# Two softmax attention layers in half-query steps, with masks taken out of the score matmuls

### Which function is being tuned?

```python
def _L2_attn_ref(x, wq, w_down, wk_up, wv_up, wo):
    ...
    H = N_HEAD                                   # 16
    D = E // H                                   # 8
    q = (x @ wq).reshape(B, T, H, D)
    lat = x @ w_down
    k = (lat @ wk_up).reshape(B, T, H, D)
    v = (lat @ wv_up).reshape(B, T, H, D)
    ...
    scale = 1.0 / jnp.sqrt(jnp.asarray(D, x.dtype))
    scores = jnp.einsum('bqhd,bkhd->bhqk', q, k) * scale
    pages = jnp.arange(T) // PAGE_SIZE           # PAGE_SIZE = 32
    allowed = pages[None, :] <= pages[:, None]
    scores = jnp.where(allowed[None, None], scores, jnp.finfo(scores.dtype).min)
    attn = jax.nn.softmax(scores, axis=-1)
    out = jnp.einsum('bhqk,bkhd->bqhd', attn, v).reshape(B, T, E)
    return out @ wo
```

### What was edited?

The work goes in eight steps, each four heads by half of the queries (512); a step's keys may start when its own maxima are set, and rows, keys and values of all steps form one order without slots. Rows have two score banks (four in the first step), keys two pairs of banks, sums two banks, one for each step in turn; the weights rotate through four rooms, and a step's sums are turned in the bank that they were added in. Row masks are no matmul any more: VectorE adds the mask and takes the maximum in one instruction. In the page layer the key mask becomes 32 more operand rows, built by GpSimd and brought in by DMA; the causal layer keeps its key mask matmul. Operands are stored and loaded by halves, each load in two.

```diff
--- before.py
+++ after.py
...
+STEPS = [(g, half) for g in range(NGROUPS - 1) for half in (0, 1)] + [(NGROUPS - 1, 1), (NGROUPS - 1, 0)]
...
+def row_units(half):
+
+    if half == 0:
+        return [(i, h, 0) for i in reversed(range(HALF_TILES)) for h in range(HG)]
+    return [(i, h + x, lo) for i in reversed(range(HALF_TILES, NTB)) for h in range(0, HG, 2) for lo in (0, GRP) for x in (0, 1)]
+
+
+def key_tiles(half):
+
...
+    row_items = []
+    for n, (_, half) in enumerate(STEPS):
+        units = [("row", n, u) for u in range(len(ROW_UNITS[half]))]
+        for k in range(LINKS):
+            if n:
+                units.insert(2 * k, ("link", n - 1, k))
+        if n:
+            units.insert(LINKS + TURN_AFTER, ("turn", n - 1, 0))
+        row_items += units
+    row_items += [("link", len(STEPS) - 1, k) for k in range(LINKS)] + [("turn", len(STEPS) - 1, 0)]
+    key_items = [("key", n, (t, pair)) for n, (_, half) in enumerate(STEPS) for t in range(len(KEY_TILES[half])) for pair in range(2)]
+    out, values, ends = [], [], []
...
+        if row_items:
+            what, n, u = row_items[0]
+            depth = 4 if n == 0 and what == "row" else 2
+            ready = min(banks) if depth == 4 else banks[used % 2]
+            if what == "turn":
+                ready = max(ready, split_done)
+            g, half = STEPS[n]
...
+                rows_set[n] = dve + 2500
...
+def store_parts(c, sp, parts, ops, heads, ready, pages_set):
+
+    ops.load_ones(sp, 0)
+    if ops.pages is not None:
+        sp.wait_ge(pages_set, 5)
+        ops.load_pages(sp, 0)
...
+            c.half_stores[half] += 16
+            store_half(sp, dram, part, half, grp(parts[part][:, o, :], half)).then_inc(c.half_stored[half], 16)
+        if n == 2:
+            sp.wait_ge(c.half_stored[0], c.half_stores[0])
+            ops.load(sp, 0, 0)
...
+                nc.gpsimd.memset(of_query, 1.0).then_inc(s_pages, 1)
+                nc.gpsimd.memset(of_key, MASKED).then_inc(s_pages, 1)
+                pool.wait_ge(s_pages, 2)
+                nc.gpsimd.affine_select(of_query, of_query, pattern=[[1, SEQ]], compare_op=ALU.is_ge, fill=0.0, base=0,
+                                        channel_multiplier=-PAGE).then_inc(s_pages, 1)
...
+        for dst, src in zip((self.q_buf[n], self.k_buf[n]), self.pages):
+            for half in range(2):
+                rows = dst[PROD_ROWS:PROD_ROWS + PAGES, half * HG * GRP:(half + 1) * HG * GRP].rearrange("p (h t) -> p h t", h=HG)
+                eng.dma_start(rows, grp(src, half).unsqueeze(1).to_broadcast([PAGES, HG, GRP])).then_inc(self.c.loaded[2 * n], 16)
...
+        eng.wait_ge(self.c.half_stored[1], self.c.half_stores[1])
+        self.load(eng, 0, 1)
         for n in range(1, BUFS):
-            self.load(eng, n)
             self.load_ones(eng, n)
-
-    def wait(self, eng, turn, n):
-
-        eng.wait_ge(self.c.loaded[n], self.base[n] + 16 + self.LOADS * (turn + 1))
-
-
-def attention_stage(c, name, ops, v, o, v_buf, weights, sums_t, small_bf, mask):
+            self.load_pages(eng, n)
+            for half in range(2):
+                self.load(eng, n, half)
+
+    def wait(self, eng, g, half):
+
+        n = 2 * (g % BUFS) + half
+        eng.wait_ge(self.c.loaded[n], self.base[n] + self.once * (half == 0) + self.LOADS * (g // BUFS + 1))
+
...
+            ops.more_loads(sp)
+            for n, (g, half) in enumerate(STEPS):
+                sp.wait_ge(s_mc, n + 1)
                 for part in range(PARTS):
-                    dst = q_buf[x[1]][PROD_ROWS + part:PROD_ROWS + part + 1, :].rearrange("p (r t) -> p r t", t=P)
-                    sp.dma_start(dst, max_rows[part * 32:(part + 1) * 32, :]).then_inc(s_rows, 16)
...
+                at, hi = half * HG * GRP + h * GRP + i % HALF_TILES * P, min((i + 1) * P, lo + GRP)
+                keys = lo // GRP * HG * GRP + h * GRP
+                nc.tensor.matmul(c.bank(bank)[:, 0:hi - lo], q_buf[g % BUFS][0:PROD_ROWS, at:at + P],
+                                 k_buf[g % BUFS][0:PROD_ROWS, keys:keys + hi - lo], start=True, stop=True).then_inc(s_rs, 1)
...
-                    ins = nc.tensor.matmul(c.bank(KEY_BANK + 2 * (u % 2) + m)[:, 0:P], mask, c.ident_bf, start=False, stop=True,
-                                           skip_group_check=True)
...
+                for m in range(2):
+                    h = 2 * pair + m
+                    keys = j // HALF_TILES * HG * GRP + h * GRP + j % HALF_TILES * P
+                    at = half * HG * GRP + (h + 1) * GRP - w
+                    ins = nc.tensor.matmul(c.bank(KEY_BANK + 2 * (unit % 2) + m)[:, 0:w], k_buf[g % BUFS][0:ROWS, keys:keys + P],
+                                           q_buf[g % BUFS][0:ROWS, at:at + w], start=True, stop=True)
+                    if key_mask is not None and on_diagonal(n, t):
+                        ins = nc.tensor.matmul(c.bank(KEY_BANK + 2 * (unit % 2) + m)[:, 0:P], key_mask, c.ident_bf, start=False, stop=True,
+                                               skip_group_check=True)
...
-                    ins = nc.tensor.matmul(bank[:, hi - lo - P:hi - lo], c.ident_bf, mask, start=False, stop=True, skip_group_check=True)
...
+                nc.scalar.activation(room_of(n, t)[:, 2 * pair:2 * pair + 2, 0:w], c.psum[:, first:first + 2, 0:w], ACT.Exp,
+                                     scale=SCORE_SCALE).then_inc(s_exp, 1)
...
-                        nc.vector.tensor_reduce(dst, bank[:, 0:hi - lo], AX.X, ALU.max, negate=True).then_inc(s_max, 1)
...
+                if i >= HALF_TILES and lo == 0:
+                    nc.vector.tensor_reduce(low, scores, AX.X, ALU.max, negate=True).then_inc(s_max, 1)
+                else:
+                    if n == 0 and u == 0:
+                        dve.wait_ge(s_mask, 2)
+                    if row_number(n, u) >= 2:
+                        dve.wait_ge(s_max, row_number(n, u) - 1)
+                    nc.vector.tensor_tensor_reduce(junk[:, row_number(n, u) % 2, 0:w], scores, wide_mask[:, GRP - w:GRP], -1.0,
+                                                   low if lo else 3.0e38, ALU.add, ALU.min, dst).then_inc(s_max, 1)
...
-    softmax_attention(4, "a4", inputs, c.x, w, c.page_bf)
+    softmax_attention(4, "a4", inputs, c.x, w, True)
...
-    softmax_attention(6, "a6", inputs, c.x, w, c.causal_bf)
+    softmax_attention(6, "a6", inputs, c.x, w, False)
...
```

More of the change, by code:

```diff
@@ L925 @@
 COLS = 32
[L926 to L945, removed]
-        choices = []
[L947 to L953, removed]
@@ new lines, with attention_order @@
+ROW_UNITS = [row_units(half) for half in range(2)]
+KEY_TILES = [key_tiles(half) for half in range(2)]
+ROWS_BEFORE = [sum(len(ROW_UNITS[half]) for _, half in STEPS[:n]) for n in range(len(STEPS) + 1)]
+TILES_BEFORE = [sum(len(KEY_TILES[half]) for _, half in STEPS[:n]) for n in range(len(STEPS) + 1)]
+MASKED_BEFORE = [HALF_TILES * n for n in range(len(STEPS) + 1)]
+def attention_order():
+    row_items = []
[10 more added lines that the diff above has]
+    out, values, ends = [], [], []
+    banks, exp_done, rows_set, keys_done = [0.0] * 4, [0.0, 0.0], {}, {}
+    added, split_done, used = 0, 0.0, 0
+    pe = act = dve = 0.0
+    while row_items or key_items or values or ends:
+        while row_items and row_items[0][0] == "link":
+            _, n, k = row_items.pop(0)
+            out.append(("link", n, k))
+            dve += 100
+            split_done = dve + 100
+        choices = []
+        if row_items:
[5 more added lines that the diff above has]
+            g, half = STEPS[n]
+            if what == "row" and u == 0 and g >= BUFS:
+                ready = max(ready, keys_done.get(2 * (g - BUFS) + 1, 1e9) + 7000)
+            if ready < 1e8:
+                choices.append((max(pe, ready + HOP), dve, "row"))
+        if key_items:
+            _, n, (t, pair) = key_items[0]
+            if n in rows_set and TILES_BEFORE[n] + t < added + 3:
+                choices.append((max(pe, exp_done[-2] + HOP, rows_set[n]), act, "key"))
@@ L954, in slot_order @@
         if values:
-            choices.append((max(pe, values_ready[values[0][0]] + HOP), pe + ENOUGH, "values"))
+            choices.append((max(pe, values[0][2] + HOP), pe + ENOUGH, "values"))
+        if ends:
+            choices.append((max(pe, ends[0][1] + HOP), pe, "finish"))
         start = min(x[0] for x in choices)
@@ L958, in slot_order @@
         pe = start
[L959 to L962, removed]
-            exp_done.append(act)
[L964 to L983, removed]
-        else:
[L985 to L990, removed]
@@ L991, in slot_order @@
-    return out + row_steps + [("finish", 0)]
+        if what == "row":
+            step, n, u = row_items.pop(0)
+            out.append((step, n, u))
+            if step == "turn":
+                pe += 60
+                dve = max(dve, pe + DELAY) + 280
+                rows_set[n] = dve + 2500
+            else:
```

(161 more changed lines are left out.)

267 lines of the change are left out of this document (105 added, 162 removed).

### What does the profiler show before the change?

The page is one execution under the profiler, slowest core; times in us unless marked ns, Lnnn a source line. Parts: engine busy times, 40 slices in busy tenths (PEclk is TensorE's granted clock), DMA queues, the critical chain, the costliest instruction groups (busy, mean ns, idle before and its releaser), DMA issues. The chain is left out here.

```text
span 1441.4 us, 15349 instructions; the slowest of 8 cores (1428.4 to 1441.4 us)
## 1 busy us (share of the span) xinstructions
PE 1102.6 (76%) x5331; PEld 572.5 (40%) x5331; DVE 824.8 (57%) x1743; ACT 491.1 (34%) x702; POOL 314.4 (22%) x208
## 2 busy tenths in 40 slices
PE   3845677776669789778389996999379997569997
PEld 2212223224256546454134434767224443323446
DVE  4899889986777337266477724212485771444204
ACT  4734233323112231332125564333205556111233
POOL 0268597970015316101200000000200000200000
PEclk9877799997578789788559997999757999555558
DMA  2537365643000000013501000000630100040000
GB/s 71 124 119 187 109 205 173 209 137 145 0 32 1 1 0 0 1 42 123 133 8 35 2 2 8 1 0 1 212 76 1 35 2 2 3 103 7 1 1 5
DMA packets 24042, 83.51 MB, mean 58 GB/s; under 512 B 5150, under 2 KB 9630, under 8 KB 21758
## 3 DMA queue, kind: packets, MB, share of 16 engines
q1 hardware_dynamic: 23966, 82.54, 20.1%
HBM read 77.54 MB, written 4.52 MB: 57 GB/s over the span
## 5 line engine op out<-in xcount | busy, mean ns | idle before, releaser
L1403 DVE TENSOR_REDUCE small<-psum 128x1 f32<-128x512 f32 (+3 forms) x384 | 193.8, 552 | 96.8 <-PE psum L1291 65.5
L662 DVE TENSOR_TENSOR_SCAN scratch<-psum,scratch 128x1024 f32<-128x1024 f32 x64 | 144.9, 2280 | 4.8 <-ACT psum L528 2.3
L528 ACT ACTIVATE psum<-weights,small 128x1024 f32<-128x1024 f32 x64 | 71.5, 1118 | 164.0 <-DVE scratch L662 163.9
L405 PE MATMUL psum<-products,constants 128*128 128x512 f32 x176 | 97.5, 686 | 21.3 <-DVE products L670 21.3
L2201 DVE SCALAR_TENSOR_TENSOR x_stream<-psum,expert_weights,x_stream 128x128 f32<-128x128 f32 x192 | 54.0, 344 | 98.1 <-PE psum L2113 91.5
L1291 PE MATMUL psum<-weights 72*128 72x512 bf16 (+3 forms) x192 | 70.7, 427 | 50.3 <-DMA weights<-q_parts 45.4
L2113 PEld LDWEIGHTS psum<-weights,scratch 128*128 128x128 f32 x832 | 100.9, 194 | 20.7 <-issue 14.1
L2113 PE MATMUL psum<-weights,scratch 128*128 128x128 f32 x832 | 105.0, 280 | 1.6 <-DVE expert_weights L2034 0.5
L1349 ACT ACTIVATE scratch<-psum 128x1024 f32<-128x1024 f32 (+1 forms) x64 | 56.0, 917 | 117.6 <-PE psum L1273 117.3
L2158 ACT ACTIVATE scratch<-psum,weights 128x512 f32<-128x512 f32 x80 | 55.0, 687 | 88.2 <-PE psum L2098 88.2
L2098 PE MATMUL psum<-scratch,weights 128*128 128x512 f32 (+1 forms) x192 | 76.9, 549 | 3.9 <-ACTq L2144 2.2
(11 more groups left out here) (374 smaller groups left out, 2123.7 us busy)
## 6 DMA issues: line engine op xcount, KB each, us to landing
normed<-bc_rows SPq DMA_DIRECT2D x43, 512.0 KB, 5.1
normed_again<-bc_rows SPq DMA_DIRECT2D x31, 512.0 KB, 5.7
normed_t<-bc_rows SPq DMA_DIRECT2D x10, 512.0 KB, 7.2
weights<-in_retention SPq DMA_DIRECT2D x1, 5068.5 KB, 18.1
weights<-in_gated_layer SPq DMA_DIRECT2D x1, 5036.5 KB, 18.1
weights<-k_parts SPq DMA_DIRECT2D x24, 192.0 KB
weights<-in_wide_experts SPq DMA_DIRECT2D x1, 4193.0 KB, 14.7
k_parts<-scratch SPq DMA_DIRECT2D x18, 128.0 KB, 2.4
```

Of the source, the lines that this page charges most:

```text
L405: ins = nc.tensor.matmul(c.bank(SUM_BANK + g), c.ident, read[:, dve_before(m) % 2, g * GRP:(g + 1) * GRP], start=False, stop=m % NSTATE == ...
L528: nc.scalar.activation(decay[m % 2], delta[b][:, k, :], ACT.Exp, scale=neg_a[:, k, n:n + 1]).then_inc(s_dec, 1)
L662: nc.vector.tensor_tensor_scan(state[:, m % DEPTH, :], decay[m % 2], inp[:, m % DEPTH, :], 0.0, ALU.mult, ALU.add).then_inc(s_st, 1)
L1403: nc.vector.tensor_reduce(dst, bank[:, 0:hi - lo], AX.X, ALU.max, negate=True).then_inc(s_max, 1)
```

### How long did it take before?

| | |
|---|---|
| median of 3 runs | 1446.53 us (1443.63 to 1448.53) |
| profiled execution, its own time | 1443.44 us |
| its span (slowest core, core 5) | 1441.4 us |
| granted TensorE clock, mean of the cores | 0.796 to 0.803 |
| PE / DVE / ACT / POOL busy | 76% / 57% / 34% / 22% |
| DVE maxima, line 1403 | 193.8 us in 384 instructions |

### What was expected?

With TensorE the limit at 35 us a group, the page layer's terms sum to 140 us against 168, the causal layer's to 145: together -51 us. Less 12 for stalls and clock, -39: 1408 us, range 1385 to 1437.

### What happened to the run time?

The kernel now needs 2.1% more time.

The changed kernel took 1480.56 us (median of 4 runs, 1475.18 to 1499.14) where the kernel before took 1447.53 us in the same job: 1.0208 times as long, 95% interval 1.0133 to 1.0283. In a later job the same kernel took 1477.26 us against 1451.98, a ratio of 1.0187 (1.0135 to 1.0238). So it is slower by 27 to 30 us, and the forecast was 39 us faster.

The account below looks back on a forecast made before the run.

Parts of the forecast that it names:

- the one-sided time: Both softmax layers: 64 of a layer's 168 us have one side of the work only; the new order overlaps nearly all.
- four groups at 35 us: Each softmax layer: at the 35 us per group of the middle groups, with TensorE the limit, four groups are 140 us.
- the rows already done: Page layer's sum: 5 us taken off the 140 us of its four groups for rows already done.
- The clock: TensorE's clock, still 0.50 at the first rows and perhaps longer: 12 us taken back, together with stalls of the fixed order.
- The late first key: SyncE issues all loads before putting the first maxima back: 25 (page) and 20 us (causal) before the first key, TensorE stalled.
- Earlier rows: Start of each layer: half loads let the rows start 3 us earlier.
- Masks out of TensorE: Row masks in both layers, key masks in the page layer: dropping their matmuls saves 20 us (page) and 10 (causal).
- The strongest way to slower: Fused mask and maximum 0.3 us longer: 75 us of VectorE, which becomes the limit; end near 1465 us; chance of slower 0.14.

### Why was the prediction wrong?

The forecast was 39 us faster; the kernel became 27 to 30 us slower. In what follows, rows are the score matmuls whose maxima VectorE takes, keys those that ScalarE exponentiates; a small step has 16 row matmuls, a big one 32.

The main cause: the new order lets rows run only one step ahead of keys, and the steps are unequal. After each small step TensorE has nothing but rows for about 9 to 13 us (ScalarE idles 8.9 to 13.5 us there), at VectorE's pace; its clock falls to 0.50, and the keys of the big step that follows begin at half speed. From its first to its last key matmul a layer took 148 and 168 us (page and causal layer) where the kernel before needed 130 and 132, at a mean clock of 0.81 and 0.76 against 0.95 and 0.93. Two runs show its two sides. Useless matmuls among those rows, which held the clock at 1.00 there, made the changed kernel 17 us faster (1.0067 times the kernel before instead of 1.0187). An order with rows two steps ahead took 9 and 16 us out of the two stretches, a part of it by moving 27 row matmuls ahead of the first key.

The Trainium skill, "TensorE: Matmul & The Clock Gate", section "A second HAM failure mode: psum-queue depth-cycling", describes a kernel whose TensorE idles briefly between groups of matmuls while it cycles through PSUM banks, and whose clock goes back and forth. This case's trace agrees: rows cycle through two banks, TensorE's row matmuls wait for VectorE at most 0.9 us at a time there, and the clock goes between 0.50 and 1.00 once in each group of four heads.

Point by point:

- **That the new order overlaps nearly all of the one-sided time, so that a layer is four groups at 35 us: the step that failed.** The forecast took the 35 us of a slot in which a whole group's keys lay ready beside the next group's rows, and used it for steps whose keys become ready only after their own rows. With the masks and the rows already done taken off, that made 115 us (page) and 125 us (causal) from first to last key; measured were 148 and 168. That is 76 us too little, more than the whole miss of 66 to 69 us.
- **The clock.** The prediction knew that it was 0.50 at the start and took back 12 us in all, for stalls too. The layers spent 56 and 81 us at half speed between first and last key, before 13 and 19. Half of the added 105 us is 53 us, as much as the 54 us by which the stretches grew. In TensorE's own cycles (length times mean clock) the stretches are 120 and 128 us, near the 115 and 125 us of the forecast. Both matches are arithmetic, and the part that a run showed is the 17 us by which the useless matmuls made the kernel faster.
- **The late first key: right in kind, too small in size.** SyncE issues all operand loads before it puts the first maxima back, and the forecast put 25 and 20 us before the first key for this. The page layer's 40 issues took 26.6 us, near the forecast, but they began 1.2 us after the first row, and the maxima needed 4 us more from their issue to the first key, so that it came 31.9 us after the first row, and 26.7 us in the causal layer. With the first maxima put back ahead of those loads it came at 15.1 and 15.2 us, and the kernel was 28 us faster, level with the kernel before. So this wait is fully on the path, and without it the loss would have been nil; but since the kernel before takes 31.2 us to its first key, it explains why nothing was gained at the start, not why the rest was lost.
- **Earlier rows.** Three us a layer were forecast for operands that are loaded by halves. The causal layer's first row comes 9.6 us sooner behind the page layer's last key than before, which is more; this holds the shorter end of the page layer too, and what each part brought was not taken apart.
- **Masks out of TensorE.** 20 and 10 us were forecast. 178 matmuls went from the page layer's stretch and 52 from the causal one's, and in TensorE cycles the stretches went from 123 and 123 us to 120 and 128. No run took the saving by itself; putting the row masks back by matmul made the kernel no faster (1.0247 times the kernel before).
- **The strongest way to slower** was a fused mask and maximum 0.3 us dearer than the plain one. Over 512 columns it costs 0.08 to 0.14 us more, and with the plain maximum and the mask matmul back the kernel got no faster. The kernel ended slower by another way.

What stays open: the clock's price and that of the missing keys by themselves were not fully parted, as the added matmuls cost time too. With the clock held at a mean of 0.97 and 0.96 the stretches were still 146.9 and 153.8 us, 17 and 22 us longer than before. And with rows two steps ahead they are still 10 and 19 us longer than before, with 42 and 58 us at half speed; one run of 21 row matmuls alone is left there in the page layer.

### What carries over to other kernels?

A steady pace read from a slot holds only while both kinds of work are ready all through it: when steps are cut smaller, ask what each engine has to do between the last item of one step and the first of the next, and whether the steps on either side are equal. Where TensorE would be fed by a slower engine for 10 us, count the half-speed time behind that stretch as well. A queue that issues bulk loads ahead of one small transfer puts all of their issue time in front of it; put the small one first.

### What did the runs show of the hardware?

- Useless work can pay. Two matmuls of 128 rows by 512 columns ahead of each of 63 row matmuls a layer, those that run with no key or value matmul among them, raised the mean clock between first and last key from 0.81 and 0.77 to 0.97 and 0.96.
- The clock fell in one run and stayed up in another at about the same recorded busy share. With the same row matmuls (72 rows of operands) issued three times each instead, TensorE's records show it busy most of the time and the clock fell nevertheless, and the kernel got 11 us slower than the changed one (core 3; window, its length, busy us of PE, PEld, DVE, ACT and POOL with numbers of instructions, clock, DMA share, GB/s):

```profile
745.00:750.00 5.00, 4.54 (x19) 1.68 (x19) 3.29 (x12) 0.00 (x0) 0.00 (x0) 0.77 0.00 0
750.00:755.00 5.00, 4.57 (x14) 1.49 (x12) 3.03 (x11) 0.00 (x0) 0.00 (x0) 0.50 0.00 0
```

  With the added matmuls of 128 rows TensorE was busy 8.86 of 10 us in such a stretch, and the clock was 1.00. Which property of the matmuls makes the difference (rows, or that they are 512 wide where some row matmuls are narrower) was not tried. The Trainium skill, "TensorE: Matmul & The Clock Gate", section "HAM oscillation — how this bites in real kernels", ties the fall to idle gaps of TensorE; here it fell at a recorded busy share of 4.54 of 5 us, in records whose ends are modelled.
